# First graph layer: GpSimd makes the first message addition of every second chunk

**Trace summary.** How to read it: one execution, slowest core, us unless ns; L and a number is a source line. 1 busy time by engine, 2 the same in 40 slices (tenths; PEclk the granted TensorE clock), 3 DMA queues, 4 the chain that set the end, 5 groups by cost and what they waited for, 6 DMA issues and landing times.

```text
span 2331.8 us, 50735 instructions
## 1 busy us (share of the span) xinstructions
PE 2141.0 (92%) x10594; PEld 1744.6 (75%) x10594; DVE 1905.0 (82%) x4416; ACT 1217.3 (52%) x3489; POOL 1421.4 (61%) x1382
## 2 busy tenths in 40 slices
PE   0799999999967999999999997499999999999995
PEld 0488888888854777777777776388888888888884
DVE  6988888888728999999999994068888888888877
ACT  1011211121212777777777779166667676766764
POOL 3433333333128666666676650778888888888844
PEclk9999999999987999999999999699999999999998
DMA  3799999999959999999999996478988888898875
GB/s 110 238 337 333 336 326 330 340 337 333 316 178 267 330 342 340 342 342 342 341 341 342 341 340 239 147 226 256 273 271 268 274 268 272 273 273 277 269 225 197
DMA packets 303482, 672.37 MB, mean 288 GB/s; under 512 B 46805, under 2 KB 171013, under 8 KB 303282
## 3 DMA queue, kind: packets, MB, share of 16 engines
q1 hardware_dynamic: 265554, 568.27, 75.2%
q0 software_dynamic: 37824, 103.12, 14.7%
HBM read 438.65 MB, written 232.60 MB: 288 GB/s over the span
## 4 chain that ended last, share of the span: by engine, by line
PE 77%; DVE 8%; issue 6%; ACT 4%; POOL 2%; DMA 1%; DVEq 0%; ACTq 0%; POOLq 0%; SPq 0%
PE ps_o L1138 37%; PE ps_o L1145 20%; PE ps_w L1112 7%; PE ps_w L1085 6%; PE ps_x L1121 6%; DVE one_hot L921 3%; ACT ring_d L689 2%; PE ps_w L1099 2%; ACT junk L676 1%; POOL gath L525 1%; DVE st_neg L940 1%; POOL gath_to L525 1%; DVE ring_c L932 1%; ACT hT L664 1%; DVE prod L878 0%
## 5 line engine op out<-in xcount | busy, mean ns | idle before, releaser
L1145 PE MATMUL ps_o<-win,one_hot 128*128 128x256 f32 x2352 | 710.4, 384 | 26.5 <-DVE one_hot L921 26.3
L878 DVE SCALAR_TENSOR_TENSOR prod<-ps_w,share,gath 128x1024 f32<-128x1024 f32 x392 | 501.5, 1279 | 97.6 <-PE ps_w L1085 73.3
L1145 PEld LDWEIGHTS ps_o<-win,one_hot 128*128 128x128 f32 x2352 | 439.3, 190 | 120.8 <-DVE one_hot L921 64.5
L525 POOL DMA_INDIRECT gath<-in_x,src_idx x196 | 214.0, 1092 | 366.3 <-DVE prod L878 358.3
L1138 PE MATMUL ps_o<-root_sb,ring_a 128*128 128x256 f32 x1568 | 404.9, 380 | 0.0
L1138 PE MATMUL ps_o<-root_sb,hT 128*128 128x256 f32 x1568 | 404.1, 380 | 0.1
L1138 PE MATMUL ps_o<-w_sb,hT 128*128 128x256 f32 x1568 | 403.4, 380 | 0.0
L555 POOL TENSOR_TENSOR pair<-prod 128x512 f32<-128x512 f32 x196 | 293.2, 1496 | 179.7 <-DVE prod L878 179.1
L671 ACT ACTIVATE ring_d<-ps_o 128x512 f32<-128x512 f32 x196 | 117.0, 597 | 526.6 <-PE ps_o L1145 526.6
L1138 PEld LDWEIGHTS ps_o<-root_sb,ring_a 128*128 128x128 f32 x1568 | 298.5, 190 | 59.6 <-issue 0.6
L664 ACT COPY hT<-ps_x 128x512 f32<-128x512 f32 x392 | 227.2, 580 | 216.4 <-PE ps_x L1121 92.2
(11 more groups left out here) (102 smaller groups left out, 2910.7 us busy)
## 6 DMA issues: line engine op xcount, KB each, us to landing
win<-msg SPq DMA_DIRECT2D x1176, 96.4 KB
msg<-blk SPq DMA_DIRECT2D x147, 520.0 KB, 5.2
ring_a<-in_xT SPq DMA_DIRECT2D x98, 512.0 KB, 6.2
hidden<-ring_d SPq DMA_DIRECT2D x98, 512.0 KB
ring_a<-hidden SPq DMA_DIRECT2D x98, 512.0 KB, 8.6
ring_b<-in_x SPq DMA_DIRECT2D x98, 512.0 KB, 9.0
mid<-ring_d SPq DMA_DIRECT2D x98, 512.0 KB
ring_a<-mid SPq DMA_DIRECT2D x98, 512.0 KB, 4.8
```

The costliest lines, as they stand in the source:

```text
L525: nc.gpsimd.indirect_dma_start(out=to[:, slot, :], out_offset=None, in_=table, in_offset=bass.IndirectOffsetOnAxis(ap=idx[:, c:c + 1], axi ...
L878: nc.vector.scalar_tensor_tensor(prod[:, c % 2, :].rearrange("p (d o) -> p d o", o=BI), ps_w[:, c % 2, :].rearrange("p (d o) -> p d o", o=BI),
L1145: nc.tensor.matmul(out_slot(n, k), one_hot[:, a[0], a[1] * P:(a[1] + 1) * P], win[:, k, 0:D], start=False, stop=True).then_inc(o_ps, 1)
```

**Timings so far.**

| what | value |
|---|---|
| median of 3 runs | 2332.65 us (2332.16 to 2334.53) |
| profiled execution | 2333.5 us, span 2331.8 us |
| busy, PE | 2141.0 us (92%) |
| busy, DVE | 1905.0 us (82%) |
| busy, ACT | 1217.3 us (52%) |
| busy, POOL | 1421.4 us (61%) |
| chain that ended last | PE 77%, DVE 8%, issue 6%, ACT 4%, POOL 2% |

**Computes.**

```python
def rgcn_layer(x, src, dst, edge_type, W, root, bias):      # d=256, 64 blocks of 4x4, 16 relations
    xj = x[src]                                             # 50000 nodes, 25000 edges sorted by dst
    out0 = x @ root + bias
    def body(out, inputs):
        r, Wr = inputs
        mask = (edge_type == r).astype(x.dtype)
        s = segment_sum(xj * mask[:, None], dst, num_segments=N)
        cnt = segment_sum(mask, dst, num_segments=N)
        h = s / jnp.maximum(cnt, 1.0)[:, None]
        hb = h.reshape(N, NUM_BLOCKS, d // NUM_BLOCKS)
        return out + jnp.einsum('nbi,bio->nbo', hb, Wr).reshape(N, d), None
    ...
h = relu(rgcn_layer(x, ..., W1, root1, bias1))              # first layer
mid = layernorm(x + rgcn_layer(h, ..., W2, root2, bias2))   # second layer
# third: out = layernorm(mid + normalized leaky_relu of mid @ W1.T and the weighted neighbour sums)
```

**Modification.** In the first layer (n == 0), the first addition of odd chunks moves from VectorE to GpSimd. It has a semaphore of its own, `pair_odd`, on which the second addition of that chunk and the product that reuses the buffer wait. VectorE's additions of even chunks raise `pair` by 2. GpSimd's gathers of the first layer run 12 tiles (6 chunks) ahead of its additions, in one list.

```diff
@@ message_sum (VectorE)
-                dve.wait_ge(m.pair, i + 1 + U)
+                if n == 0 and c % 2:
+                    dve.wait_ge(m.pair_odd, w * 4 + k // 4 + 1 + U)
+                else:
+                    dve.wait_ge(m.pair, i + 1 + U)
@@ GpSimd
-            def add_pairs(m):
+            def add_pairs(m, n):
                 def op(v, k, w):
-                    if k % 2:
+                    if k % 2 or n == 0 and k // 2 % 2 == 0:
                         return
...
                     nc.gpsimd.tensor_tensor(in_halves(pair, c % 4, 8), in_halves(prod, c % 2, 16)[:, :, 0:8],
-                                            in_halves(prod, c % 2, 16)[:, :, 8:16], ALU.add).then_inc(m.pair, 1)
+                                            in_halves(prod, c % 2, 16)[:, :, 8:16],
+                                            ALU.add).then_inc(m.pair if n else m.pair_odd, 1)
...
-                    if n == 1:
-                        ops += [(add_pairs(m), 0)]
+                    if n < 2:
+                        ops += [(add_pairs(m, n), 0)]
...
-                    run_ahead(pool, stage(fast, 0), z, n, loop=False)
+                    run_ahead(pool, stage(fast, 12), z, n, loop=False)
@@ products (VectorE)
-                    dve.wait_ge(m.pair, i - 2 + 1 + U)
+                    if n == 0 and c % 2:
+                        dve.wait_ge(m.pair_odd, w * 4 + k // 4 - 1 + 1 + U)
+                    else:
+                        dve.wait_ge(m.pair, i - 2 + 1 + U)
@@ add_pairs (VectorE)
-                    if k % 2:
+                    if k % 4:
                         return
...
-                                            in_halves(prod, c % 2, 16)[:, :, 8:16], ALU.add).then_inc(m.pair, 1)
+                                            in_halves(prod, c % 2, 16)[:, :, 8:16], ALU.add).then_inc(m.pair, 2)
```

More of the change, by code:

```diff
@@ L268, in __init__ @@
                                                                       own("raw"))
+                self.pair_odd = own("pair_odd")
                 self.inter, self.mT_ps, self.mT, self.q_ps = own("inter"), own("mT_ps"), own("mT"), own("q_ps")
@@ L741, in then @@
                 dve.wait_ge(dve_done, chain[0])
-            prime(dve, fast.hot, slow_run.hot, fast.prod, slow_run.prod, fast.pair, slow_run.pair, fast.raw, slow_run.raw, fast.inter, slow_run.inter,
+            prime(dve, fast.hot, slow_run.hot, fast.prod, slow_run.prod, fast.pair, slow_run.pair, fast.pair_odd, slow_run.pair_odd, fast.raw, slow_run.raw, fast.inter, slow_run.inter,
                   hot_ready, summed, y_ready, y_squared)
```

**Effect.** Change in run time: -0.2%.

| | before | after |
|---|---|---|
| median of 20 runs each | 2333.55 us | 2328.34 us |
| lowest to highest | 2330.31 to 2335.6 us | 2325.76 to 2331.78 us |
| span of the profiled execution | 2331.8 us | 2325.9 us |

The ratio is 0.998, with a 95% interval from 0.9974 to 0.9986: the change takes off 5.2 us by the medians (3.3 to 6.1 by the interval), about 0.2%.

What follows compares the result with a forecast made beforehand. The prediction took TensorE to bound most of the first layer and VectorE its start; seven additions at 0.4 us each gave 2.8 us off, hence 2329.8 us, range 2326.5 to 2333.8 us.

Steps and rivals of the forecast that it cites:

- TensorE sets the pace through most of the layer, so additions taken from VectorE there end nothing sooner: First layer's steady part: TensorE busy 170 of 170 us, VectorE 147; relieving VectorE only makes it wait longer.
- The gain is made in the run-up before the first one-hot, by seven additions: First product (52.88 us) to first one-hot (85.08 us): seven moved additions of 0.61 us each, 4.3 us at most.
- 0.4 us remain of each addition, 2.8 us in all: VectorE before the first one-hot: each moved addition frees 0.61 us, less 0.2 us guessed for two hand-overs between engines.
- GpSimd keeps up, with 3.7 us of work against 4.2 us of VectorE for two chunks: GpSimd before the first one-hot: two gathers of 1.09 us and one addition of 1.50 us fit VectorE's two chunks.
- A gather lands late in the steady part: Strongest way to a slower end: 0.1 us on each of 98 pairs of chunks, less 3 us, ending at 2339 us.
- TensorE's node products wait for the first one-hot: Start of the first layer: TensorE's node products can't begin before VectorE's first one-hot at 85.08 us.
- TensorE then starts 3 us earlier and carries that to the end of the layer: First layer behind the first one-hot: TensorE's start comes 3 us sooner and that lead lasts to the layer's end.
- The later layers are merely shifted: Layers after the first: they start sooner by the first layer's lead and are otherwise unaffected.

**Why the prediction was right in direction and too small.**

- *TensorE sets the pace through most of the layer, so additions taken from VectorE there end nothing sooner.* Right. With only the 91 moved additions behind the start, the kernel took 2333.98 us beside 2333.22, ratio 1.0002 (0.9993 to 1.0011), and VectorE's wait for TensorE from 150 to 650 us grew from 62.4 to 107.8 us.
- *The gain is made in the run-up before the first one-hot, by seven additions.* Right, and this shorter run-up is the main cause of the measured outcome. With only those seven on GpSimd the kernel took 2329.38 us beside 2333.22, ratio 0.9983 (0.9974 to 0.9992), against 0.998 (0.9974 to 0.9986) for all 98. The stretch from the first product to the first one-hot fell from 32.20 to 28.85 us with all 98, and to 28.86 us with the seven.
- *0.4 us remain of each addition, 2.8 us in all.* Somewhat small: 0.48 us each, 3.35 us. Of the 0.61 us that an addition took of VectorE's sequence, 0.13 us were lost, where the prediction guessed 0.2 us for two hand-overs between the engines. It took GpSimd's addition at 1.50 us, as it is in the second layer; in the run-up it takes 1.27 us, so the pair is there sooner.
- *GpSimd keeps up, with 3.7 us of work against 4.2 us of VectorE for two chunks.* It does, with nothing to spare: 3.95 us from one of its additions to the next, against 3.92 us of VectorE. With the gaps of 0.15 and 0.30 us at its gathers the list was longer than the sum of its rows, and its addition is now by turns on the chain that ended last.
- *A gather lands late in the steady part.* It did not: from 150 to 650 us VectorE was held up by GpSimd once, for 1.2 us.
- *TensorE's node products wait for the first one-hot.* Not those of the first tile: before, they start at 83.59 us, ahead of the one-hot at 85.08 us, and it is the tile's message sum (its one-hot product) that waits 0.38 us for it. The product of the second tile stands behind that sum, so the step held all the same.
- *TensorE then starts 3 us earlier and carries that to the end of the layer.* It does, but this step left out a term. TensorE starts its first tiles at 1.2 GHz and rises to 2.4 GHz some microseconds later. Before, it rose between 90.3 and 91.9 us, in its third tile; after, between 83.9 and 85.3 us, in its second. From the first message sum to the last ReLU the traces show 588.33 and 588.44 us in the two kernels with the old run-up, 586.79 and 585.71 us in the two with the short one, and 585.3 to 585.4 us in four kernels whose TensorE was kept busy with products nobody read and was at full speed there. So in these traces the stretch behind the short run-up was another 1.5 to 2.7 us shorter. VectorE's smaller load is not the reason: at full speed the kernels with and without the change take the same 585.43 us. Why the rise comes sooner behind the short run-up no run shows, and the stretch differs by 1.1 us between the two kernels with the same short run-up.
- *The later layers are merely shifted.* Nearly: they add some tenths of a microsecond either way. The whole change ended the first layer 5.35 us sooner and the span 5.9; with the seven additions alone it was 5.8 and 5.0 us.

In the two profiled executions the first layer ends 5.35 us sooner: 3.35 us of shorter run-up, about 1.5 us of TensorE's earlier rise, and 0.5 us that lay ahead of the first product, which are scatter and belong to no part of the change. The median of 20 runs is 5.2 us lower (3.3 to 6.1), where 2.8 were forecast; that it comes so near to the sum of one pair of traces is in part luck. Only the first term is shown in total times as well: the seven additions alone took off 3.8 us (1.9 to 6.1), and with TensorE at full speed in its first tiles, by unread products, the kernel took 2328.2 us with the change and 2331.87 us without, 3.7 us apart (0.34 of them due to the unread products, by the traces), and none of the 11 runs of the one reaches those of the other. The second term is shown in traces only. Having TensorE at full speed in the first tiles of the kernel before ended its layer 1.8 us sooner in its trace (2.5 us off the layer, but a start 0.7 us later), and by timed runs took off 0.5 us (between 2.6 us faster and 1.6 us slower). Its size in the mean is open.

**What to carry to other kernels.**

Taking work from an engine that waits for another through the steady part paid here only in the stretch where that engine is the one waited for, the filling of the pipeline ahead of the first tile: 7 of 98 moved additions made the gain. Look for that stretch in the timeline, and time the helper there with its whole list, gaps included. And where TensorE starts behind such a run-up, look at the durations of its first matmuls: in these traces the first tiles at half speed cost 0.3 to 3.1 us against full speed, and that differed from kernel to kernel.

**What the runs showed of the hardware.**

GpSimd's addition of two 128x512 inputs has no single length. In the run-up its median is 1.27 us, in the steady part of the first layer 1.31 us, and in the second layer, where the kernel is unchanged, 1.60 us. VectorE's own instruction can be the longer one: in the second layer, beside an addition of GpSimd from 1004.30 us that takes only 1.25 us, VectorE's second addition from 1004.38 takes 1.46 us in place of 0.41. The Trainium skill, "GPSIMD Engine Reference", section "Specifications", says that GpSimd shares its SBUF interfaces with VectorE and meets contention with instructions of VectorE that have two SBUF inputs. That fits these rows, VectorE's second addition having two such inputs; no run here isolates it. The Trainium skill, "GPSIMD Engine Reference", section "Engine selection", has GpSimd about twice as slow as VectorE for elementwise work of two inputs; 1.27 us against VectorE's 0.68 us for the same addition is 1.9 times.

The clock column of the windows reads 1.00 ahead of TensorE's first rise, where its record has not begun; the start at half speed shows only in the durations of equal matmuls (1.91 and 1.03 us for four). The Trainium skill, "TensorE: Matmul & The Clock Gate", section "What's actually happening", says that "the default state is throttled, and activity releases the throttle". The traces agree: with 36 unread products ahead of the layer and 2 per chunk, TensorE ran its first tile at 1.03 us for the four matmuls, without them at 1.91.
